# VectorE's attention and pre-scan steps a quarter of a scan unit earlier in its order

## The chip, the cores and the metric

The kernel runs on one core of a Trainium2 chip. The metric is the device time of one execution in microseconds. All the engines work from instruction queues of their own, in the order in which the program lists the instructions for each, and they wait for each other by semaphores.

## What is computed

The input is a batch of four images of 128 channels and 32 x 32 positions in float32. Four blocks follow each other, each with a group normalisation in front and a residual sum behind. Cut to its core:

```python
x = x + L0(gn(x))   # attention: 4 heads of 32, softmax over 1024 positions, projection
x = x + L1(gn(x))   # 3x3 convolution of signs, minus one of products of three signs, halved
x = x + L2(gn(x))   # 3x3 convolution of signs with ternary weights, scaled per channel
x = x + L3(gn(x))   # state-space block:
#   layer norm, W_in -> (xin, z); xc = silu(causal conv of 4 taps); dbl = xc @ W_x
#   dt = softplus(dbl[:8] @ W_dt + b_dt); h_t = exp(dt * A) * h_(t-1) + dt * B_t * x_t  (256 x 16 states)
#   y = sum over states of h_t * C_t, + xc * D; y = y * silu(z); out = y @ W_out
```

## The kernel before

The work of the whole program is one list of steps, made by `order_of_work` (L143). A step has a place (a number, in scan units), a thread, an image or a turn, and a name. The threads are S (a few setup steps), A (attention), G (everything from the first convolution to the input of the scan: the pre-scan stages) and B (the scan itself). Each engine goes through the same list and issues the instructions that are its own.

The scan (thread B) has eight turns, two halves of the positions for each of four images. A turn has 16 units. A unit is 128 rows (32 channels by 4 states) of two sets of states, and has these steps: GpSimd multiplies the scan's input (L496), ScalarE makes two decays (L701) into two PSUM banks, VectorE runs two scans (L1070) at the unit's places .0 and .5, GpSimd weighs the two states with C (L509) and TensorE sums the states of four units (L898). A decay needs the bank that the scan of the unit before has read; GpSimd's weighing needs both scans of its unit. Twice in a turn a gate (L1075, L1080, VectorE) follows, then a projection (L904).

Attention (thread A) works in quarters of 256 queries, four for an image. For the row maxima of a quarter there are 16 scores (L757, TensorE) and 16 maxima (L950, VectorE), each over 512 keys, at the places .25 and .75. A fold (six small instructions of VectorE, L965 to L975) makes three bfloat16 pieces of the negated maxima, TensorE turns them (L766) and ScalarE copies them to a row (L574). The quarter's 16 exponentials, at .0 and .5, are a score with the maximum subtracted (L774 first, then L778, TensorE) and ScalarE's exponential (L583). Products with the values and row sums follow (L794), then a normalisation (L587, L589 on ScalarE, L979 on VectorE), the projection (L803) and the residual sum (L984). The maxima of the next quarter run beside the exponentials of this one. Their scores take turns on a ring of three PSUM banks (L322 to L328): TensorE makes a new score in a bank when the user before it has been taken, by VectorE for a maximum, by ScalarE for an exponential. With maxima and exponentials alternating, an exponential's bank was a maximum's before, and the other way round.

The pre-scan stages (thread G) alternate between TensorE, ScalarE and VectorE on one PSUM bank (g_bank). VectorE's part are the products of signs (L998, L1000), the residual sums (L1004, L1009), the layer norm (L1014), the taps of the causal convolution (steps x0 and x1, L1030), a copy (L1038) and parts of the softplus (L1048 to L1055).

Attention of images 0 and 1 is ahead of the scans; from the first scan on, image j's scans run beside the attention and the pre-scan stages of later images, and after the attention of image 3 scans remain.

The order of an engine is set by `work_of(lag)` (L175): the list sorted by place, with `lag` added to every step that is not of thread B.

```python
def work_of(lag):
    return sorted(WORK, key=lambda s: s[0] + (0.0 if s[1] == "B" else lag))
```

TensorE uses a lag of 0 (L908). SyncE (L453), GpSimd (L511), ScalarE (L704) and VectorE (L1087) use `LAG = 0.3` (L78).

Of the kernel before, what the change touches and what calls it, by code (L numbers as in the profile page):

```python
# [75 lines left out]
A_BEGINS = -20.0  # L76
M_AHEAD = 3
LAG = 0.3  # L78


def unit_of(n):
# [8 lines left out]
def is_soft(step):  # L90
    return isinstance(kind(step), tuple) and kind(step)[0].startswith("soft")
# [83 lines left out]
def work_of(lag):  # L175

    return sorted(WORK, key=lambda s: s[0] + (0.0 if s[1] == "B" else lag))
# [5 lines left out]
def build(nc, x, pack, raw, out):  # L183
    scan_dram = nc.dram_tensor("scan_dram", (2, TILES, 32, 2, HALF), F32, kind="Internal").ap()
    bc_dram = nc.dram_tensor("bc_dram", (2, BC_ROWS, HALF), F32, kind="Internal").ap()
    with ExitStack() as ctx:
# [196 lines left out]
        def _(sp):  # L383
# [68 lines left out]

            for _, thread, j, step in work_of(LAG):  # L453
                if thread == "G":
                    g_step(j, step)
                if thread == "B":
                    b_step(j, step)
# [4 lines left out]
        def _(pool):  # L462
# [47 lines left out]

            for _, thread, j, step in work_of(LAG):  # L511
                if thread == "G":
                    g_step(j, step)
                if thread == "B":
                    b_step(j, step)

        @block.scalar
        def _(act):
# [15 lines left out]
            def a_step(j, step):  # L534
# [41 lines left out]
                if kind(step) == "ex":  # L576
                    _, q, kp, h = step
                    if q > 0 or kp >= 2:
                        act.wait_ge(pv_done.sem, pv_done.at(j, (q, kp - 2) if kp >= 2 else (q - 1, kp + 2)))
                    elif j > 0:  # L580
                        act.wait_ge(pv_done.sem, pv_done.at(j - 1, (QUARTERS - 1, kp + 2)))
                    act.wait_ge(ex_scored.sem, ex_scored.at(j, step[1:]))
                    act.activation(probs[:, kp % 2 * HEADS + h, :], bank_of[j, step], ACT.Exp).then_inc(ex_taken.sem, 1)  # L583
# [119 lines left out]

            for _, thread, j, step in work_of(LAG):  # L704
                if thread == "S":
# [211 lines left out]
        def _(dve):  # L917
            def setup(n):
                signs = sign1[:, :, :].rearrange("p (a b) o -> p a b o", b=3)
                first_two = pair[:, 0:12, :].rearrange("p a b -> p (a b)").rearrange("p (k o) -> p k o", k=3)  # L920
                if n == 0:
                    dve.wait_ge(par_loaded, 16)
                    dve.tensor_copy(ident_b[:, :], p("ident")).then_inc(dve_ready, 1)
                if n == 2:
                    dve.wait_ge(act_ready, 1)
                    dve.tensor_scalar(minus_a[:, :], minus_a[:, :], -1.0, None, ALU.mult).then_inc(dve_ready, 1)
                if n == 4:
                    dve.wait_ge(act_ready, 2)
                    dve.scalar_tensor_tensor(first_two, signs[:, :, 0, :], -1.0, signs[:, :, 1, :], ALU.mult,
                                             ALU.mult).then_inc(dve_ready, 1)  # L930
                if n == 5:
                    dve.wait_ge(dve_ready, 3)
                    dve.tensor_tensor(prod1[:, :, :], first_two, signs[:, :, 2, :], ALU.mult).then_inc(dve_ready, 1)
                if n == 8:
                    dve.wait_ge(act_ready, 4)
                    dve.tensor_tensor(ternary[:, :, :].rearrange("p k o -> p (k o)"), sign2[0], sign2[1],
                                      ALU.add).then_inc(dve_ready, 1)
                if n == 9:
                    dve.wait_ge(act_ready, ACT_SETUP)
                    dve.tensor_scalar(alpha[:, :], abs_sum[:, 0:1], abs_sum[:, 1:2], 0.5 / (KK * C), ALU.add,  # L940
                                      ALU.mult).then_inc(dve_ready, 1)
                if n == 10:
                    dve.wait_ge(dve_ready, 6)
                    dve.memset(soft_d, 0.0).then_inc(dve_ready, 1)
# [95 lines left out]
            def soft_step(j, step):  # L1040
                def done(ins):
                    ins.then_inc(g_dve.sem, 1)

                (part, hf), m = step
                left = xs[:, half(hf)]
                if part == "soft_b":
                    dve.wait_ge(g_act.sem, g_act.at(j, (f"exp{hf}", m)))
                    done(dve.tensor_scalar(soft_d, GB, 1.0, -1.0, ALU.add, ALU.add))  # L1048
                    dve.wait_ge(g_dve.sem, g_dve.at(j, (f"d{hf}", m)))
                    done(dve.tensor_tensor(left, GB, soft_d, ALU.subtract))  # L1050
                if part == "soft_c":
                    dve.wait_ge(g_act.sem, g_act.at(j, (f"log{hf}", m)))
                    done(dve.tensor_tensor(left, GB, left, ALU.add))
                    dve.wait_ge(g_dve.sem, g_dve.at(j, (f"c{hf}", m)))
                    done(dve.tensor_tensor(dt[:, hf, :], dt[:, hf, :], left, ALU.add))  # L1055
# [28 lines left out]
                        dve.wait_ge(stored.sem, stored.at(turn - 1, "y"))  # L1084
                    dve.tensor_tensor(y_out[:, :], YB, res[:, j % 2, half(m)], ALU.add).then_inc(y_ready.sem, 1)

            for _, thread, j, step in work_of(LAG):  # L1087
                if thread == "S":
                    setup(step)
                if thread == "A":  # L1090
                    a_step(j, step)
                if thread == "G":
                    if is_soft(step):
                        soft_step(j, step)
                    else:
                        g_step(j, step)
                if thread == "B":
                    b_step(j, step)
# [56 lines left out]
```

## Time and profile before

| what | value |
| --- | --- |
| time, median of 2 runs | 1215.8 us (1207.59 to 1224.0) |
| the profiled execution | 1216.02 us |
| its span, first to last instruction | 1214.2 us |
| TensorE (PE) matmuls | 905.2 us, 75% of the span |
| VectorE (DVE) | 677.7 us, 56% |
| GpSimd (POOL) | 634.0 us, 52% |
| ScalarE (ACT) | 517.2 us, 43% |
| mean granted TensorE clock | 0.739 |
| chain that ended last | PE 38%, DVE 16%, issue 10%, POOL 7%, ACT 5%, DMA 3% |

PEld is TensorE's weight load, which runs beside its matmuls. An instruction's L number is the line of the kernel. In a timeline a row has the start in us from the span's start, its length in us, engine, line and operation, the tiles out<-in with partitions by elements, how many instructions were merged into it, and in brackets how long the engine had been idle before it and what ended that. In a view of waits a row has who waited for whom, the total in us, how many times, and the longest. A granted clock of 1.00 is 2.4 GHz, 0.50 is 1.2 GHz, and values between are means over both.

### The profile page before, as it was taken

How to read it: one execution, taken by the hardware profiler on the slowest of the kernel's cores; microseconds unless marked ns; L12 is line 12 of the kernel's file. 1: busy time of each engine (PE TensorE's matmuls, PEld its weight loads, DVE VectorE, ACT ScalarE, POOL GpSimd, SP SyncE). 2: the span in 40 equal slices, each digit the busy share in tenths (PEclk: the TensorE clock that was granted, in tenths of full speed). 3: DMA queues.
4: the chain of work that ended last, by engine and by line, in shares of the span. 5: the costliest groups of instructions: out<-in, count | busy, mean ns of one | idle time of the engine just before them, and what ended most of it. 6: DMA issues, size and time to landing. Idle time of an engine off the chain costs nothing.

```text
span 1214.2 us, 13921 instructions
## 1 busy us (share of the span) xinstructions
PE 905.2 (75%) x4956; PEld 429.7 (35%) x4960; DVE 677.7 (56%) x879; ACT 517.2 (43%) x869; POOL 634.0 (52%) x347
## 2 busy tenths in 40 slices
PE   6999999889887989789888988787967531341223
PEld 2665654444344434344344433343422100100000
DVE  3454432444577575775586655766464565475453
ACT  2355324534453354454543445343553452352221
POOL 1000000005467564567485464467687767799796
PEclk8799887876676997778686977668577755655556
DMA  4000000012011311022112201022112202212210
GB/s 169 1 2 1 1 18 1 3 68 104 21 54 60 114 39 56 5 90 93 42 47 80 79 27 52 3 101 82 68 51 103 73 32 90 93 71 90 101 60 9
DMA packets 23860, 68.42 MB, mean 56 GB/s; under 512 B 1136, under 2 KB 1136, under 8 KB 23664
## 3 DMA queue, kind: packets, MB, share of 16 engines
q1 hardware_dynamic: 23792, 67.52, 15.0%
q8 instruction: 41, 0.67, 0.2%
q14 instruction: 27, 0.22, 0.1%
HBM read 56.51 MB, written 11.01 MB: 56 GB/s over the span
## 4 chain that ended last, share of the span: by engine, by line
PE 38%; DVE 16%; issue 10%; POOL 7%; ACT 5%; DMA 3%; POOLq 0%; SPq 0%; DVEq 0%; ACTq 0%
PE score L778 7%; PE acc L794 7%; DVE state L1070 6%; PE score L757 5%; PE y_acc L898 5%; POOL state L509 4%; DVE mx L950 2%; DMA arena<-bc_dram 2%; POOL inp L496 2%; PE g_bank L838 2%; PE score L774 2%; PE g_bank L870 2%; PE g_bank L865 2%; DVE neg_max L969 1%; PE g_bank L875 1%
## 5 line engine op out<-in xcount | busy, mean ns | idle before, releaser
L509 POOL TENSOR_TENSOR state<-state,arena 128x1024 f32<-128x1024 f32 x128 | 301.2, 2354 | 130.6 <-DVE state L1070 125.4
L496 POOL TENSOR_TENSOR inp<-arena 128x1024 f32<-128x1024 f32 x128 | 303.3, 2369 | 77.3 <-DMA arena<-scan_dram 39.0
L778 PE MATMUL score<-q_sb,k_sb 32*128 32x256 f32 x924 | 282.5, 451 | 0.0
L757 PE MATMUL score<-k_sb,q_sb 32*128 32x512 f32 x444 | 256.0, 754 | 8.2 <-ACT probs L583 6.7
L701 ACT ACTIVATE decay<-arena,minus_a 128x512 f32<-128x512 f32 x256 | 175.3, 687 | 160.8 <-DVE state L1070 112.4
L950 DVE TENSOR_REDUCE mx<-score 128x1 f32<-128x512 f32 x222 | 149.5, 679 | 153.8 <-PE score L757 135.5
L583 ACT ACTIVATE probs<-score 128x512 f32<-128x512 f32 x231 | 136.6, 593 | 211.5 <-PE score L778 211.1
L778 PEld LDWEIGHTS score<-q_sb,k_sb 32*128 32x128 f32 x924 | 200.9, 226 | 28.5 <-issue 3.0
L898 PE MATMUL y_acc<-state,par 128*32 128x512 f32 x512 | 90.6, 844 | 138.1 <-POOL state L509 138.1
L1070 DVE TENSOR_TENSOR_SCAN state<-decay,carry,inp 128x512 f32<-128x512 f32 x128 | 160.2, 1272 | 48.5 <-POOL inp L496 33.1
L1070 DVE TENSOR_TENSOR_SCAN state<-decay,inp 128x512 f32<-128x512 f32 x128 | 153.3, 1212 | 52.4 <-POOL inp L496 39.7
L479 POOL TENSOR_TENSOR dtx<-dt,xc 128x512 f32<-128x512 f32 x16 | 21.8, 1377 | 251.9 <-DVE dt L1055 251.9
L774 PE MATMUL score<-rows,ones_b 32*128 32x512 bf16 x231 | 100.8, 443 | 38.8 <-DVE mx L950 37.4
L794 PE MATMUL acc<-probs,v_t 128*32 128x256 f32 x1024 | 108.0, 504 | 4.4 <-ACT probs L583 4.4
L794 PE MATMUL acc<-probs,ones_f 128*32 128x256 f32 x1024 | 103.7, 486 | 0.0
L757 PEld LDWEIGHTS score<-k_sb,q_sb 32*128 32x128 f32 x444 | 74.9, 214 | 67.2 <-issue 62.1
L898 PEld LDWEIGHTS y_acc<-state,par 128*32 128x32 f32 x512 | 17.1, 136 | 196.5 <-issue 109.6
L507 POOL COPY carry<-state 128x2 f32<-128x2 f32 x64 | 12.9, 202 | 109.5 <-DVE state L1070 109.4
L774 PEld LDWEIGHTS score<-rows,ones_b 32*128 32x128 bf16 x231 | 21.7, 94 | 114.8 <-issue 113.2
L1030 DVE SCALAR_TENSOR_TENSOR g_bank<-raw_x,par,g_bank 128x512 f32<-128x512 f32 x48 | 36.3, 756 | 42.6 <-ACT g_bank L657 41.5
L794 PEld LDWEIGHTS acc<-probs,ones_f 128*32 128x32 f32 x1024 | 41.3, 141 | 39.5 <-issue 28.0
L794 PEld LDWEIGHTS acc<-probs,v_t 128*32 128x32 f32 x1024 | 32.4, 133 | 55.5 <-issue 43.1
(146 smaller groups left out, 902.0 us busy)
## 6 DMA issues: line engine op xcount, KB each, us to landing
arena<-scan_dram SPq DMA_DIRECT2D x64, 512.0 KB
arena<-bc_dram SPq DMA_DIRECT2D x64, 256.0 KB
scan_dram<-dt SPq DMA_DIRECT2D x8, 512.0 KB, 2.7
scan_dram<-dtx SPq DMA_DIRECT2D x8, 512.0 KB, 2.7
arena<-raw_dram SPq DMA_DIRECT2D x1, 2880.0 KB, 13.8
x_in<-x_dram SPq DMA_DIRECT2D x4, 512.0 KB, 4.6
out_dram<-y_out SPq DMA_DIRECT2D x8, 256.0 KB, 5.4
par<-pack_dram SPq DMA_DIRECT2D x1, 847.5 KB, 7.4
```

The costliest lines, as they stand in the source:

```text
L496: pool.tensor_tensor(inp[:, (turn * UNITS_B + n) % 3, :, :], rep[tile % 4][:, 1, :].unsqueeze(1).to_broadcast([128, 2, HALF]), bc[slot][:, ...
L509: pool.tensor_tensor(states, states, bc[slot][:, 1, :, :], ALU.mult).then_inc(weighted_ready.sem, 1)
L583: act.activation(probs[:, kp % 2 * HEADS + h, :], bank_of[j, step], ACT.Exp).then_inc(ex_taken.sem, 1)
L701: act.activation(decay[:, i, :], rep[tile % 4][:, 0, :], ACT.Exp, scale=minus_a[:, at:at + 1]).then_inc(decay_ready.sem, 1)
L757: pe.matmul(bank, queries[head, at:at + 128], keys[head, half(kh)], start=True, stop=True).then_inc(mx_scored.sem, 1)
L774: pe.matmul(bank, ones_b[head, :], rows[head, quarter(q)].unsqueeze(1).to_broadcast([DH, 2, QUARTER]), start=True, stop=False)
L778: last = pe.matmul(bank[:, n * QUARTER:(n + 1) * QUARTER], keys[head, at:at + 128], queries[head, quarter(q)], start=False, stop=(n == 1))
L794: last = pe.matmul(bank[head, :], ones_f[:, :] if sums else v_t[:, 2 * kp + n, head], probs[:, kp % 2 * HEADS + h, n * QUARTER:(n + 1) * Q ...
L898: last = pe.matmul(YB[t * 32:(t + 1) * 32, :], p("sum_states"), state[:, at % STATES, i, :], start=(qp == 0 and i == 0), stop=(qp == 1 and ...
L950: dve.tensor_reduce(mx[:, c, h, kh:kh + 1], bank_of[j, step], AX.X, ALU.max).then_inc(mx_taken.sem, 1)
L1030: done(dve.scalar_tensor_tensor(GB, raw_x[:, hf, k:k + HALF], p("conv_w")[:, at:at + 1], GB, ALU.mult, ALU.add))
L1070: dve.tensor_tensor_scan(state[:, at % STATES, i, :], decay[:, i, :], inp[:, at % 3, i, :], 0.0 if m == 0 else carry[:, n, i:i + 1], ALU.m ...
```

## The change

VectorE gets a lag of its own, 0.05 in place of 0.3. Nothing else differs.

```diff
 LAG = 0.3
+LAG_VECTOR = 0.05
...
-            for _, thread, j, step in work_of(LAG):
+            for _, thread, j, step in work_of(LAG_VECTOR):
                 if thread == "S":
                     setup(step)
```

What it does to VectorE's list, for a stretch of turn 2 (`max` is a maximum):

```
before: scan 2/0, scan 2/1, max, x0, fold 3, scan 3/0, max, scan 3/1, max, x1, scan 4/0, max, scan 4/1, max, norm 2, scan 5/0, max, add 2
after:  scan 2/0, max, x0, scan 2/1, fold 3, max, scan 3/0, max, scan 3/1, x1, max, scan 4/0, max, scan 4/1, norm 2, max, scan 5/0, add 2
```

Around the first gate of that turn, with three maxima named:

```
before: scan 9/0, max a, gate 0, scan 9/1, max b, scan 10/0, max c
after:  max a, scan 9/0, max b, gate 0, scan 9/1, max c
```

## Rows read from the trace of the kernel before

**Rows 1.** Busy time by stretch: length, engines in us (instructions), granted clock, DMA share, GB/s.

```profile
0.00:277.00 277.00, 253.77 (x1734) 145.11 (x1736) 110.55 (x218) 117.90 (x209) 8.03 (x14) 0.87 0.08 30
277.00:912.00 635.00, 545.52 (x2900) 257.37 (x2902) 403.03 (x497) 294.67 (x503) 384.61 (x210) 0.75 0.17 60
912.00:1214.20 302.20, 105.90 (x325) 27.19 (x324) 164.14 (x165) 104.67 (x159) 241.33 (x124) 0.60 0.19 72
405.00:441.00 36.00, 35.69 (x228) 17.51 (x231) 24.16 (x32) 18.22 (x33) 22.50 (x12) 1.00 0.25 89
575.00:600.00 25.00, 19.58 (x95) 8.50 (x87) 12.39 (x21) 12.09 (x20) 9.68 (x6) 0.59 0.09 30
```

**Rows 2.** Waits of PE, DVE and ACT, 340 to 900 us.

```profile
PE score L774 <- DVE mx L950: 30.6, 32, 3.0
...
PE score L766 <- DVE pieces L975: 25.2, 8, 6.2
...
DVE mx L950 <- PE score L757: 49.5, 35, 4.2
...
ACT probs L583 <- PE score L778: 136.4, 82, 5.4
...
ACT decay L701 <- DVE state L1070: 12.4, 14, 1.8
```

**Rows 3.** Timeline of DVE, 584 to 590 us, behind the taps.

```profile
586.83 1.22 DVE L1070 TENSOR_TENSOR_SCAN state<-decay,inp 128x512 f32<-128x512 f32 x1
...
587.97 0.67 DVE L950 TENSOR_REDUCE mx<-score 128x1 f32<-128x512 f32 x1
```

**Rows 4.** Timeline of PE, 624 to 629 and 584 to 590 us.

```profile
624.61 0.69 PE L757 MATMUL score<-k_sb,q_sb 32*128 32x512 f32 x1
...
627.91 0.37 PE L774 MATMUL score<-rows,ones_b 32*128 32x512 bf16 x1 [2.19 <-DVE mx L950]
...
588.78 0.58 PE L774 MATMUL score<-rows,ones_b 32*128 32x512 bf16 x1 [3.00 <-DVE mx L950]
```

**Rows 5.** Timeline of DVE, 624 to 641 us, from gate to fold.

```profile
624.50 0.75 DVE L1075 SCALAR_TENSOR_TENSOR y_acc<-xc,par,y_acc 128x512 f32<-128x512 f32 x1 [2.28 <-PE y_acc L898]
...
625.97 1.21 DVE L1070 TENSOR_TENSOR_SCAN state<-decay,inp 128x512 f32<-128x512 f32 x1
...
627.10 0.67 DVE L950 TENSOR_REDUCE mx<-score 128x1 f32<-128x512 f32 x1
...
640.28 0.18 DVE L975 CAST pieces<-neg_max 128x8 bf16<-128x8 f32 x1
```

**Rows 6.** Waits of PE, 361 to 378, 499 to 514, 624 to 641 us.

```profile
PE score L774 <- DVE mx L950: 2.5, 2, 2.1
...
PE score L774 <- DVE mx L950: 2.2, 1, 2.2
...
PE score L774 <- DVE mx L950: 2.6, 2, 2.2
```

**Rows 7.** Timeline of DVE, 434 to 446 us, the fold at 438 us.

```profile
436.17 1.28 DVE L1070 TENSOR_TENSOR_SCAN state<-decay,carry,inp 128x512 f32<-128x512 f32 x1
...
437.37 0.67 DVE L950 TENSOR_REDUCE mx<-score 128x1 f32<-128x512 f32 x1
...
438.34 1.65 DVE L967 CAST pieces<-neg_max 128x8 bf16<-128x8 f32 x1
...
440.02 2.27 DVE L969 TENSOR_TENSOR neg_max<-neg_max,pieces 128x8 f32<-128x8 f32 x1
```

**Rows 8.** Timeline of DVE, 570 to 579 us, the fold at 575 us.

```profile
572.71 2.34 DVE L1030 SCALAR_TENSOR_TENSOR g_bank<-raw_x,par,g_bank 128x512 f32<-128x512 f32 x3 [1.61 <-ACT g_bank L657]
...
575.37 0.17 DVE L969 TENSOR_TENSOR neg_max<-neg_max,pieces 128x8 f32<-128x8 f32 x1
```

**Rows 9.** Timeline of POOL, 434 to 446 and 564 to 582 us.

```profile
437.60 2.35 POOL L509 TENSOR_TENSOR state<-state,arena 128x1024 f32<-128x1024 f32 x1 [0.39 <-DVE state L1070]
...
579.58 0.19 POOL L507 COPY carry<-state 128x2 f32<-128x2 f32 x1 [5.67 <-DVE state L1070]
```

## The prediction

> **What bounds the kernel now.** I read the busy time by stretch first [rows 1]. It splits the run into three. Until 277 us there is attention alone: no scan has run, so no maximum can be moved past one. From 277 to 912 us attention, the pre-scan stages and the scans run together, and TensorE is the fullest engine: 545.5 of 635 us, with VectorE at 403. From 912 us only the chain of image 3 and the scans are left, and GpSimd is the fullest (241 of 302 us). The change therefore acts on the middle stretch and, less, on the end.
>
> Next I read who waits for whom in the middle stretch [rows 2]. TensorE stands still for two things that VectorE makes. The first is L774, the first matmul of an exponential's score: it waits for its bank, and the bank's user before it is a row maximum that VectorE has not taken yet (30.6 us in 32 waits). The second is L766, the turning of the folded maxima: it waits for the six small instructions of a fold (25.2 us in 8 waits, one for each quarter). The timelines then show what VectorE does at those places, below.
>
> **The change, part by part.** No instruction is added or removed, no DMA is moved, and the orders of the other four queues stay. In VectorE's order alone, attention and pre-scan steps come a quarter of a unit earlier. A maximum has its place at .25 or .75 of a unit and a scan at .0 or .5, so before the maximum of .25 stands at .55, behind the scan of .5, and after it stands at .30, ahead of it. While scans and maxima run together each maximum so passes one scan. A fold passes none (.90 becomes .65, both between two scans): the same instructions stand in front of it, but the last maximum is now ahead of the last scan and not behind it.
>
> *Maxima earlier.* In [rows 3] a maximum stands behind a scan and starts 1.14 us after it (587.97 minus 586.83); TensorE waits 3.00 us for it [rows 4]. One scan less in front is worth at most this 1.14, and nothing where the score was not ready. But 9.5 us of the 30.6 don't count. Four of the folds (two of each image) end a stretch in which VectorE works without a pause from the gate to the fold: 624.50 to 640.46 in [rows 5]. There TensorE waits for maxima (2.5, 2.2 and 2.6 us; the fourth, at 773 us, reads 2.2 again [rows 6]) and then waits for the fold in any case, so what it saves before the fold it loses at it. That leaves 26 waits with 21.1 us. Seven are over 1 us: five of them I count at 1.14, two at the 0.7 by which the score had been ready, 7.1 in all. Of the 19 short ones (9 us) a little more than half had their score ready before the scan began, 5.1 us. With 1.1 us of the same kind between 277 and 340 us that is 13.3 us off. Bounds: nothing, and all 30.6.
>
> *Folds later.* Nine folds lie behind the first scan, the eight of [rows 2] and one at 311 us. Behind a gate (four folds): the maximum now stands ahead of the gate, and VectorE would have to wait for its score, whose last matmul ends at 625.30 [rows 4], where the gate began at 624.50: 0.8 us later through the whole stretch, 3.2 in all. Behind a late last maximum (two folds, like the one at 438 us): the scan at 436.17 used the time in which the score was still being made, and the maximum followed it at 437.37 [rows 7]; after, the scan of 1.2 us comes behind the maximum, 2.4 in all. Behind a convolution step (three folds, like the one at 575 us): L1030 waits for ScalarE and starts at 572.71 [rows 8]; the scan that had long been done comes between it and the fold, 3.6 in all. Sum 9.2 us more. Bounds: nothing (the fold hidden behind other matmuls) and 9.2.
>
> *Folds longer.* In [rows 7] two of the six small instructions take 1.65 and 2.27 us, and both end with a GpSimd multiplication (437.60 plus 2.35 is 439.95, where the first ends at 439.99) [rows 9]. At 575 us GpSimd stood idle (5.67 us before 579.58 [rows 9]) and the subtraction took 0.17 us [rows 8]. With a scan right in front of the folds at 311 and 575 us GpSimd has new work just then. I count one multiplication for each, 2.35 us, since the first cast can still be through before it starts: 4.7 us more. Bounds: nothing, and both stalls for both folds, 7.2.
>
> The Trainium skill, "SBUF — State Buffer", section "Who interferes with whom", says that a VectorE instruction with two SBUF inputs, or a cast in a two-port mode, shares a port pair with GpSimd, and that the later one is blocked for the whole of the other. The trace agrees (2.27 against 0.17 us), and by the rule both folds would meet every multiplication that GpSimd has ready, the 7.2 of the bound and so 2.5 us more than I count.
>
> *What queues behind.* Behind a maximum that waits on VectorE stands a scan. For the scan wait GpSimd's weighing, which is not short of time before 912 us, and the next decay on ScalarE, with the exponentials behind it in ScalarE's queue. That cover is ScalarE's lead: it waits for scores 136.4 us in 82 waits, 1.66 us each, and for scans only 12.4 us [rows 2]. A maximum's own 0.67 us fits in it. I count nothing; were the cover gone, the second rival says what it costs.
>
> *Clock.* TensorE's granted clock is at its upper level (2.4 GHz, 1.00) from 405 to 441 us, where TensorE is busy for 35.7 of 36 us, and between the levels at 0.59 from 575 to 600 us, where it is busy for 19.6 of 25 [rows 1]. By the terms above its idle time stays nearly what it is (13.3 less, 9.2 and 4.7 more). But the idle time is in fewer pieces, and I count 3 us off; bounds nothing and 24, worked out with the first rival.
>
> *The end.* After 912 us pre-scan steps pass scans too, but nearly all of them wait for TensorE or ScalarE anyway, and GpSimd is what is full [rows 1]. I count nothing, with one or two scans of 1.2 us to either side as bounds.
>
> Sum: 1216.0 (the profiled execution) minus 13.3, plus 9.2, plus 4.7, minus 3 gives 1213.6, say 1214. The profiled execution lies at the median of the runs shown (1215.8), which themselves differ by 16 us. A change of about 2% is what a measurement of this kernel can tell from none, so this is a forecast of no change that shows.
>
> **The rivals.**
>
> *The clock recovers (faster).* Waits for maxima are what breaks up TensorE's work between folds, and without them it could stay at the upper level. At 0.75 on the mean, half of the 635 us are at the lower level, 317 us. TensorE is idle for 89.5 us there [rows 1]; 13.3 less is 15%, and 15% of 317 us at twice the speed gives back 24 us. With the folds later but not longer: 1216 minus 13.3, plus 9.2, minus 24 gives 1188. For it: 1.00 against 0.59 in [rows 1]. Against it: the fold's wait stays in every quarter. The Trainium skill, "TensorE: Matmul & The Clock Gate", section "A second HAM failure mode: psum-queue depth-cycling", says that short idle times between groups of matmuls that cycle through PSUM banks make the clock go up and down and cost throughput. By that rule this rival is the result; the trace agrees so far as its low stretches are those with waits.
>
> *Scans held back (slower).* VectorE already waits before 35 maxima, 49.5 us [rows 2], 1.4 us each. With a scan behind each such wait, and 0.67 us of the maximum, the scan comes 2.1 us later, which is over ScalarE's 1.66. If ScalarE's exponentials then come late by a scan of 1.21 us at 32 maxima, TensorE loses 39 us: 1216 minus 13.3, plus 9.2, plus 4.7, plus 39 gives 1256; with two thirds of them it is 1243. It decides where the wait for a score and the maximum together exceed ScalarE's lead. Against it: TensorE is slowest just where VectorE waits for it, and there ScalarE has time too.
>
> *The folds take it all (no gain).* If each quarter is paced by its fold, none of the 13.3 counts: 1216 plus 9.2 plus 4.7 gives 1230, within 2%.
>
> **How the numbers follow.** I give the forecast 0.52, the clock 0.22, the held scans 0.10 and the folds 0.16. The forecast's own range is 1197 (all 30.6 us off for the maxima) to 1230 (none off, and the whole stalls in the folds). For 8 in 10 the range reaches down to the clock rival and a little beyond, 1186, and up to 1236, past the folds; what is left is most of the held scans and the far end of the clock. Faster by over 2% (below 1191.7) takes most of the clock rival and a little of the forecast's own lower end: 0.21. Slower by over 2% (above 1240) is the held scans: 0.10. Within 2%: 0.69.
>
> **What would show it.** Right: TensorE's waits for maxima at L774 fall from 30.6 us to under 20, with none left behind the gates; its waits for folds at L766 rise from 25.2 to 33 or more; the folds at 311 and 575 us, which met an idle GpSimd, become longer by about one multiplication. Wrong: a granted clock of over 0.80 from the first scan to the last attention step speaks for the clock; ScalarE's waits of decays for scans well over 12.4 us, with TensorE waiting for exponentials, for the held scans; waits at L766 that do not rise would overturn the fold terms.

## The result and the profile after

The changed kernel takes 1287.5 us (median of 2 runs, 1287.4 to 1287.5) against 1215.8 before: a ratio of 1.059, with a 95% interval of 1.052 to 1.067. It is slower by some 72 us. A ratio here and below counts only those runs of a kernel that lie within 1.5% of its fastest, so it can differ a little from the quotient of the two medians.

The busy time by stretch of the kernel after; the second cut is put where the last normalisation of attention ends, at 966.0 us:

```profile
0.00:277.00 277.00, 253.80 (x1735) 146.03 (x1738) 110.29 (x217) 118.31 (x210) 8.01 (x14) 0.87 0.08 30
277.00:966.00 689.00, 572.03 (x2882) 264.87 (x2881) 418.03 (x496) 296.61 (x499) 376.40 (x206) 0.71 0.15 54
966.00:1285.60 319.60, 111.08 (x341) 28.23 (x342) 167.10 (x167) 106.16 (x161) 248.76 (x129) 0.61 0.19 71
```

Before, the same normalisation ends at 904.7 us, so the stretch with the same work is a little shorter than the middle one of [rows 1]:

```profile
277.00:904.70 627.70, 541.22 (x2882) 256.18 (x2884) 401.48 (x496) 293.44 (x502) 377.47 (x205) 0.75 0.17 60
```

The first stretch is the same. The middle one has the same 2882 matmuls and is 61.3 us longer. Half of that is TensorE standing still (689.0 less 572.0 is 117.0 us, before 86.5: 30.5 more). The other half is TensorE being slower at the same matmuls: 30.8 us more busy time, with the mean granted clock at 0.71 in place of 0.75. Another 10 us come in the stretch behind it.

The waits say what TensorE stood still for. Here are those of the kernel after, from 340 us to shortly before the end of the middle stretch, first TensorE's and then two of VectorE's and ScalarE's:

```profile
PE score L767 <- DVE pieces L976: 30.9, 6, 7.0
PE score L775 <- DVE mx L951: 19.5, 26, 2.2
PE score L758 <- ACT probs L584: 10.7, 7, 2.2
PE g_bank L871 <- ACT xc L652: 9.9, 4, 3.4
PE g_bank L882 <- DVE xs L1054: 9.8, 2, 4.9
PE y_acc L905 <- DVE y_gated L1081: 5.6, 4, 2.2
PE g_bank L866 <- ACT lnp L640: 5.1, 2, 2.6
PE g_bank L846 <- DVE triple L1001: 4.2, 2, 2.2
...
DVE mx L951 <- PE score L758: 129.1, 58, 6.8
...
ACT decay L702 <- DVE state L1071: 57.3, 47, 3.1
```

and the smaller ones of the kernel before in its stretch, beside [rows 2]:

```profile
PE g_bank L870 <- ACT xc L651: 6.7, 4, 1.9
PE g_bank L881 <- DVE xs L1053: 4.1, 3, 2.3
PE score L757 <- ACT probs L583: 1.8, 3, 1.3
...
PE g_bank L845 <- DVE triple L1000: 0.9, 1, 0.9
...
PE g_bank L865 <- ACT lnp L639: 0.5, 1, 0.5
```

(After the change every line number is one higher.) The wait at which the change works did become shorter: TensorE waits for maxima 19.5 us instead of 30.6. But most of what TensorE waits for besides became longer. Folds (L767) and products (L846) cost 5.7 and 3.3 us more; gates (L905, none before) and the softplus of the pre-scan stages (L882) 5.6 and 5.7; exponentials (L758) 8.9; ScalarE's part of the pre-scan stages (L871, L866) 3.2 and 4.6. That is 37.0 more against 11.1 less, net 25.9 of the 30.5.

Two places show how. First the fold that at 311 us had met an idle GpSimd. VectorE of the kernel after:

```profile
313.26 1.22 DVE L1071 TENSOR_TENSOR_SCAN state<-decay,inp 128x512 f32<-128x512 f32 x1
...
314.99 2.27 DVE L972 CAST pieces<-neg_max 128x8 bf16<-128x8 f32 x1
317.30 2.25 DVE L974 TENSOR_TENSOR neg_max<-neg_max,pieces 128x8 f32<-128x8 f32 x1
```

and GpSimd beside it:

```profile
314.87 2.35 POOL L510 TENSOR_TENSOR state<-state,arena 128x1024 f32<-128x1024 f32 x1
317.18 2.34 POOL L497 TENSOR_TENSOR inp<-arena 128x1024 f32<-128x1024 f32 x1
```

The scan in front of the fold releases GpSimd's weighing, and behind the weighing GpSimd goes on at once with the multiplication of the next input. One small instruction of the fold ends with the first (317.26 beside 317.22), the next with the second (319.55 beside 319.52). Two multiplications, not one, and the fold is 5.4 us long where it was 1.2.

The second place is a gate. VectorE of the kernel after:

```profile
442.04 1.27 DVE L1071 TENSOR_TENSOR_SCAN state<-decay,carry,inp 128x512 f32<-128x512 f32 x1
445.53 0.69 DVE L951 TENSOR_REDUCE mx<-score 128x1 f32<-128x512 f32 x1 [2.22 <-PE score L758]
446.14 0.75 DVE L1076 SCALAR_TENSOR_TENSOR y_acc<-xc,par,y_acc 128x512 f32<-128x512 f32 x1
```

and TensorE:

```profile
441.46 1.92 PE L899 MATMUL y_acc<-state,par 128*32 128x512 f32 x16
...
444.37 1.12 PE L758 MATMUL score<-k_sb,q_sb 32*128 32x512 f32 x2
447.67 2.47 PE L905 MATMUL y_acc<-y_gated,par 128*128 128x512 f32 x4 [2.17 <-DVE y_gated L1081]
```

The gate's sum is ready at 443.38 (441.46 plus 1.92). VectorE, idle, waits for the score of the maximum that now stands ahead of the gate; TensorE makes that score last, ending at 445.49. So the gate is 2.76 us late, and TensorE, whose next instruction is the projection (L905), stands still for 2.17 us. Before, the gate ran while that score was being made (by TensorE from 430.64 to 431.76 us), and TensorE went on to the projection without a wait. VectorE's gate and TensorE's projection of the kernel before:

```profile
429.73 0.76 DVE L1075 SCALAR_TENSOR_TENSOR y_acc<-xc,par,y_acc 128x512 f32<-128x512 f32 x1 [1.33 <-PE y_acc L898]
```

```profile
431.69 1.98 PE L904 MATMUL y_acc<-y_gated,par 128*128 128x512 f32 x4
```

### The profile page after: what moved, and what is told of

It reads as the page before. It is cut to its first block, busy times and chain, and to the rows that moved or that the text cites. A ratio compares the mean times of both kernels' runs of the same rounds, so it can differ in the third digit from the quotient of the medians.

```text
span 1285.6 us, 13921 instructions
## 1 busy us (share of the span) xinstructions
PE 936.9 (73%) x4956; PEld 439.1 (34%) x4960; DVE 695.4 (54%) x879; ACT 521.1 (41%) x869; POOL 633.2 (49%) x347
## 4 chain that ended last, share of the span: by engine, by line
PE 32%; DVE 16%; issue 11%; ACT 7%; POOL 6%; DMA 6%; SPq 1%; POOLq 0%; DVEq 0%; ACTq 0%
DVE state L1071 6%; PE score L758 5%; PE score L779 5%; PE acc L795 5%; POOL state L510 4%; PE y_acc L899 4%; DMA arena<-bc_dram 4%; PE g_bank L839 2%; PE g_bank L871 2%; PE g_bank L866 2%; DVE g_bank L1031 2%; DVE mx L951 2%; PE y_acc L905 1%; PE score L775 1%; DMA arena<-scan_dram 1%
## 5 line engine op out<-in xcount | busy, mean ns | idle before, releaser
L779 PE MATMUL score<-q_sb,k_sb 32*128 32x256 f32 x924 | 290.9, 460 | 0.0
L758 PE MATMUL score<-k_sb,q_sb 32*128 32x512 f32 x444 | 267.5, 784 | 13.8 <-ACT probs L584 13.4
L779 PEld LDWEIGHTS score<-q_sb,k_sb 32*128 32x128 f32 x924 | 206.4, 232 | 30.9 <-issue 4.1
L480 POOL TENSOR_TENSOR dtx<-dt,xc 128x512 f32<-128x512 f32 x16 | 20.9, 1323 | 251.4 <-DVE dt L1056 251.4
L775 PE MATMUL score<-rows,ones_b 32*128 32x512 bf16 x231 | 103.0, 453 | 25.7 <-DVE mx L951 25.2
L758 PEld LDWEIGHTS score<-k_sb,q_sb 32*128 32x128 f32 x444 | 77.7, 221 | 76.2 <-issue 73.9
L795 PEld LDWEIGHTS acc<-probs,v_t 128*32 128x32 f32 x1024 | 32.8, 135 | 59.1 <-issue 44.7
```

Source lines behind the costliest of these rows:

```text
L758: pe.matmul(bank, queries[head, at:at + 128], keys[head, half(kh)], start=True, stop=True).then_inc(mx_scored.sem, 1)
L775: pe.matmul(bank, ones_b[head, :], rows[head, quarter(q)].unsqueeze(1).to_broadcast([DH, 2, QUARTER]), start=True, stop=False)
L779: last = pe.matmul(bank[:, n * QUARTER:(n + 1) * QUARTER], keys[head, at:at + 128], queries[head, quarter(q)], start=False, stop=(n == 1))
L795: last = pe.matmul(bank[head, :], ones_f[:, :] if sums else v_t[:, 2 * kp + n, head], probs[:, kp % 2 * HEADS + h, n * QUARTER:(n + 1) * Q ...
```

## The experiments

Each kernel below is timed against the kernel before on the same chip. In those that move only some of the steps, VectorE's list is that of before; for each step of the scan (scan, gate, output) `old` and `new` count the other steps that stand ahead of it before and after the change, `passed` are those in between, and one line chooses:

```diff
+def vector_work():
...
+    for n, s in enumerate(before):
...
+        target = max(ahead, new if CHOSEN else old)
+        out += others[ahead:target]
+        out.append(s)
...
-            for _, thread, j, step in work_of(LAG):
+            for _, thread, j, step in vector_work():
```

Counted in the two lists, the change makes 161 steps of the scan come later: 107 scans passed by one maximum, 42 scans passed by a pre-scan step or a residual sum (some by a maximum too), 8 gates and 4 outputs.

**Maxima alone.** Every maximum that stands right behind a scan goes ahead of it (129 swaps).

```diff
+        if s[1] == "A" and kind(s[3]) == "mx" and out and out[-1][1] == "B" and kind(out[-1][3]) == "scan":
+            out.insert(len(out) - 1, s)
```

> The order of the kernel before, with each maximum that stands directly behind a scan moved ahead of that one scan (129 swaps); gates, output sums and pre-scan steps keep their places. Queue theory (VectorE stands at maxima whose score is not ready, and scans and gates stand behind): 45 to 65 us slower than before, VectorE's waits before maxima at 110 us or more from the first scan to the last attention step. Gate theory (the loss is from maxima that passed gates and from pre-scan steps): under 15 us slower. Collision theory (a scan that ends right before a fold or the products sets GpSimd to work beside VectorE's instructions with two SBUF inputs): 30 to 60 us slower, folds of 5 us instead of 1.2 at 311 and 575 us.

Measured: 1233.4 us against 1214.2, ratio 1.016 (1.013 to 1.020). The part of the change that was to bring the gain is a loss of 19 us by itself (four of the swapped scans so come to stand right ahead of a fold; the kernel of 138 scans below is without these). It fits none of the three expectations: too much for the gate theory, too little for the other two.

**The rest early, maxima late.** Lag 0.3 for maxima and setup, 0.05 for the other steps.

```diff
+        return LAG if s[1] == "S" or kind(s[3]) == "mx" else LAG_VECTOR
```

> All of the change but the maxima: pre-scan steps, folds, normalisations and residual sums at the lag of 0.05, maxima at 0.3. Queue and collision theories: within 10 us of before. Pre-scan theory (VectorE's pre-scan steps ahead of scans hold the scans): 25 us or more slower.

Measured: 1285.4 us against 1214.2, ratio 1.059 (1.056 to 1.063). This tells nothing apart: here 36 pre-scan steps pass maxima too, which the change does not do, and its first scan starts at 290.4 us, against 276.8 before and 279.1 with the change, so that much of the loss lies ahead of the scans.

**Without GpSimd's long multiplications.** Before and after, both multiplications of GpSimd over 32 columns in place of 512; the other columns of the scan's input and of the weighed states are left out.

```diff
-                    pool.tensor_tensor(states, states, bc[slot][:, 1, :, :], ALU.mult).then_inc(weighted_ready.sem, 1)
+                    pool.tensor_tensor(states[:, :, 0:32], states[:, :, 0:32], bc[slot][:, 1, :, 0:32], ALU.mult).then_inc(weighted_ready.sem, 1)
```

(and the same for L496 from the fourth unit on)

> The kernel before with GpSimd's two multiplications of a unit cut from 512 to 32 columns in each half (from the fourth unit on, so the scan's input and the weighed states are wrong in the other columns); order, semaphores and DMAs stay. Takes the collisions with GpSimd away from VectorE and ends the stretch in which GpSimd is full. Every theory: 100 us or more faster than before, mostly after the last attention step; the stretch up to there shorter by 10 to 30 us.

> The changed kernel with GpSimd's two multiplications cut in the same way (the same columns are left wrong). Queue theory: still 40 us or more slower than the kernel before with the same cut. Collision theory: under 20 us slower than it, with folds of 1.2 us in both.

Measured: before with the cut 1165.5 us, after with the cut 1201.4. The cut makes the kernel before 49 us faster, where 100 or more had been expected. The change costs 36 us, between what the two theories had expected, where GpSimd's multiplications are short, and 72 where they are long. So half of the loss goes with the multiplications; but half remains, and the waits of the second kernel's middle stretch show what it is:

```profile
ACT decay L703 <- DVE state L1072: 57.0, 49, 3.0
...
PE score L768 <- DVE pieces L977: 12.2, 4, 3.9
...
PE score L759 <- ACT probs L585: 11.1, 7, 2.5
...
PE g_bank L883 <- DVE xs L1055: 10.5, 3, 4.9
...
PE y_acc L906 <- DVE y_gated L1082: 6.6, 4, 2.2
```

Decays wait for scans, TensorE for exponentials, softplus and gates as in the whole change (in the kernel before with the cut 14.3, 6.7 and 3.0 us, and nothing for gates); only the wait for folds is less than half of the change's 33.4.

**Scans behind a maximum, scans behind a pre-scan step, all scans.**

```diff
+        target = max(ahead, new if passed and (name == "scan" and all(is_max(o) for o in passed)) else old)
```

```diff
+        target = max(ahead, new if passed and (name == "scan" and not all(is_max(o) for o in passed)) else old)
```

```diff
+        target = max(ahead, new if passed and (name == "scan") else old)
```

> Only the 107 scans that the change puts behind one maximum and nothing else are put there; the other 54 steps of the scan thread that it moves (42 scans behind a pre-scan or other attention step, 8 gates, 4 output sums) stay as before. Pre-scan theory (the loss comes from scans that now stand behind a pre-scan step which waits for TensorE or ScalarE): 5 to 20 us slower than before. Collision theory (the loss comes from a scan right before a fold or the products): 10 to 25 us. Even theory (every moved scan costs the same): 45 us.

> Only the 42 scans that the change puts behind a pre-scan step (or the residual sum, once), with the maximum between them where there is one. Pre-scan theory: 35 to 60 us slower than before. Collision theory: 15 to 30 us. Even theory: 19 us.

> The change without its 12 gates and output sums: the 107 and the 42 scans together. If the gates cost nothing: 70 us slower than before, as the change. If TensorE's projection waiting for a gate that stands behind a maximum costs what the trace shows (5.6 us of waits at the projection and what follows): 55 to 65 us.

Measured against 1211.3: 1236.3 (1.020, 1.017 to 1.023), 1238.5 (1.023, 1.018 to 1.028) and 1261.2 (1.039, 1.033 to 1.045). So 25, 27 and 50 us: they add up, and 22 of the 72 are left for the gates and outputs. All scans had been expected to lose 55 us or more.

**The scans ahead of folds and products, and the others.** Of the 149 scans, 11 come to stand right ahead of a fold (9) or of the products of signs (2). The first kernel moves these, the second the other 138.

```diff
+        target = max(ahead, new if passed and (name == "scan" and len(others) > new and kind(others[new][3]) in ("fold", "products")) else old)
```

> Only the 11 scans that the change puts right in front of a fold (9) or of the products of signs (2). Collision theory: 25 to 40 us slower than before, with folds of about 5 us and products of about 5 us in all of them. Pre-scan theory: under 15 us. Even theory: 5 us.

> The 149 scans of the change without the 11 that come right before a fold or the products. If the folds' collisions with GpSimd are a part of their own (27 us of the 47): 15 to 25 us slower than before. If late scans cost wherever they stand: 40 us or more.

Measured: the 11 scans 1238.0 against 1211.3 (1.022, 1.018 to 1.025), the other 138 scans 1236.4 against 1211.8 (1.020, 1.014 to 1.025): 27 and 25 us, together the 50 of all scans. Eleven steps cost as much as 138. The lines of VectorE for the small instructions of the nine folds and for the products show it (busy time and mean ns of one); before, in the middle stretch:

```profile
L969 DVE TENSOR_TENSOR neg_max<-neg_max,pieces 128x8 f32<-128x8 f32 x9 | 14.0, 1554 | 0.3
L967 DVE CAST pieces<-neg_max 128x8 bf16<-128x8 f32 x9 | 10.3, 1140 | 0.3
...
L971 DVE CAST pieces<-neg_max 128x8 bf16<-128x8 f32 x9 | 5.9, 650 | 0.3
L1000 DVE TENSOR_TENSOR triple<-pair,padded 128x1024 bf16<-128x1024 bf16 x2 | 3.4, 1704 | 0.1
L998 DVE TENSOR_TENSOR pair<-padded 128x1024 bf16<-128x1024 bf16 x2 | 2.3, 1134 | 2.9 <-ACT padded L604 2.9
```

with the 11 scans moved:

```profile
L1014 DVE CAST pieces<-neg_max 128x8 bf16<-128x8 f32 x9 | 20.4, 2267 | 0.3
L1016 DVE TENSOR_TENSOR neg_max<-neg_max,pieces 128x8 f32<-128x8 f32 x9 | 9.8, 1087 | 0.3
L1012 DVE TENSOR_TENSOR neg_max<-neg_max,pieces 128x8 f32<-128x8 f32 x9 | 9.7, 1082 | 0.3
...
L1041 DVE TENSOR_TENSOR pair<-padded 128x1024 bf16<-128x1024 bf16 x2 | 5.6, 2777 | 1.1 <-ACT padded L647 1.1
L1043 DVE TENSOR_TENSOR triple<-pair,padded 128x1024 bf16<-128x1024 bf16 x2 | 5.4, 2716 | 0.1
L1018 DVE CAST pieces<-neg_max 128x8 bf16<-128x8 f32 x9 | 3.7, 410 | 0.3
```

With the casts and subtractions not shown, which keep their undisturbed 0.17 to 0.19 us (3.2 us in sum before, 1.7 here), the folds' five lines sum to 33.4 us before and 45.3 with the 11 scans moved, the products' two to 5.7 and 11.0: 17.2 us more on VectorE. TensorE's waits for folds (25.2 us before) and products (0.9) rise by as much, 17.8:

```profile
PE score L809 <- DVE pieces L1018: 39.4, 9, 7.0
...
PE g_bank L888 <- DVE triple L1043: 4.5, 2, 2.2
```

The middle stretch of this kernel (to the same normalisation, at 927.7 us) shows that TensorE also slowed down, with 550.1 us for the 2882 matmuls that took 541.2 before:

```profile
277.00:927.70 650.70, 550.09 (x2882) 260.27 (x2881) 413.19 (x495) 293.12 (x500) 376.66 (x205) 0.74 0.16 58
```

The others are another kind. With the 138 scans moved, in the middle stretch, decays wait for scans 58.4 us and TensorE for exponentials 10.7, where the same stretch before has 14.6 and 4.1:

```profile
ACT decay L744 <- DVE state L1113: 58.4, 50, 3.1
...
PE score L817 <- DVE mx L993: 18.6, 30, 2.1
...
PE score L800 <- ACT probs L626: 10.7, 7, 2.2
```

The wait for maxima has its fall here (33.8 to 18.6 us), and the kernel is slower all the same. Its profile says where. Of its 25 us 7 are lost ahead of the first scan (image 1's second residual sum is 7.1 us late), in a stage in which the order is that of the kernel before; 2.5 more by the first scan itself, which now stands behind a maximum; 7 are lost behind the last normalisation (316.4 us against 309.5); and from its first scan at 286.4 us to that normalisation TensorE stands still for 94.4 us, 8 more than before, while its matmuls take the 541.4 us of before:

```profile
286.43:922.50 636.07, 541.67 (x2874) 256.59 (x2875) 407.41 (x496) 295.38 (x497) 376.62 (x205) 0.75 0.16 59
```

**The 11 scans with short multiplications.** The kernel of the 11 scans with the cut of GpSimd's multiplications.

> The 11 scans right before folds and products again, now with GpSimd's two multiplications cut to 32 columns (the same columns are left wrong as before). If these 11 scans cost their 27 us by setting GpSimd to work beside the fold: within 8 us of the kernel before with the same cut (1165.5). If they cost it by standing in VectorE's queue: 15 us or more above it.

Measured: 1164.8 us (1156.7 to 1175.9), where the kernel before with that cut took 1165.5 (1161.6 to 1169.4). Of the 27 us nothing is left that these runs could show, and TensorE's wait for folds is 9.8 us against 7.5. So the 11 scans cost by GpSimd's long multiplications; what they cost by standing ahead of the fold with their own 1.2 us is at most a few us.

**Folds first.** The converse: in the kernel before, the last scan ahead of each of the nine folds goes behind the fold, and so also behind the maximum (and in five places the pre-scan step) that stood between.

```diff
+        target = max(ahead, folds[0] + 1 if name == "scan" and last else old)
```

> The kernel before with the last scan in front of each of the nine folds put behind the fold, so that its unit's weighing on GpSimd starts after the fold. Collision theory: folds of 1.2 to 2.5 us instead of 5, 10 to 25 us faster than before. Queue theory (only the order against the scores counts): within 5 us of before.

Measured: 1203.4 us (1187.3 to 1209.0) against 1211.8, ratio 0.984 (0.975 to 0.993). It is a small gain, 8 us by the medians and 19 by the ratio, where 10 to 25 had been expected, and two of the four runs lie among those of the kernel before. The fold at 575 us is as short as it was, and the one of [rows 7], which took 2.27 us for its subtraction, now has:

```profile
434.67 0.17 DVE L1015 TENSOR_TENSOR neg_max<-neg_max,pieces 128x8 f32<-128x8 f32 x1
```

In the whole middle stretch TensorE waits 2.7 us for folds, before 25.2:

```profile
PE score L812 <- DVE pieces L1021: 2.7, 2, 1.8
```

**Gates late.** The 8 gates and 4 outputs go behind the maximum, and the 12 scans right behind them with them.

```diff
+        target = max(ahead, new if name in ("gate", "out") else old)
```

> Only the 8 gates and 4 output sums are put behind the maximum that the change puts ahead of them, with the 12 scans right behind them, which then stand behind one more maximum. If the parts of the change add up (the change cost 72 us, without the gates 47): 15 to 30 us slower than before. If the gates matter only together with late scans: under 8 us.

Measured: 1255.3 us against 1211.8, ratio 1.036 (1.031 to 1.041), 44 us alone, where 22 were left of the whole and 15 to 30 had been expected. TensorE's two waits are those of the whole change:

```profile
PE g_bank L924 <- DVE xs L1096: 9.8, 2, 4.9
...
PE y_acc L947 <- DVE y_gated L1123: 6.6, 4, 2.2
```

Of the 44, part is not of the gates by their place: in its profile image 1's second residual sum, ahead of the first scan, is already 11.7 us late (279.1 against 267.4), in a stage in which the order is that of the kernel before. So the profile leaves some 28 us behind it (39.4 less 11.7). From the first scan to the last normalisation TensorE stands still 10.8 us more than before and takes 19.1 us more for its matmuls:

```profile
289.28:947.10 657.82, 560.57 (x2882) 261.93 (x2880) 398.33 (x496) 292.68 (x499) 377.35 (x205) 0.73 0.16 57
```

Read so in their profiles, from the first scan to the last normalisation, the three parts nearly add up to the whole. TensorE's idle time grows by 14.1 us with the 11 scans, 7.9 with the other 138 and 10.8 with the gates, 32.8 in sum (the change: 30.5); its matmuls take 8.7, 0.2 and 19.1 us more, 28.0 in sum (the change: 28.5).

**Gates late with short multiplications, and only the scans behind the gates.** The second keeps gates and outputs in place and moves only the 12 scans.

```diff
+        target = max(ahead, pending, old)
+        pending = new if name in ("gate", "out") else 0
```

> The 24 moves around the gates (8 gates and 4 outputs behind a maximum, 12 scans behind the maximum after them) with GpSimd's two multiplications cut to 32 columns, which leaves the scan's inputs and the weighed states of the other columns wrong. The kernel before with that cut took 1165.5 us; with whole multiplications the 24 moves cost 44 us. Theory: the gate is late for TensorE's projection, which stands in front of everything TensorE does next, and that has nothing to do with GpSimd: 30 us or more remain, 1195 to 1215. Rival, collisions: the gate's two instructions over 512 columns and the scan behind them now meet GpSimd's multiplications, and without these nothing is left, as with the scans ahead of the folds: 1160 to 1175. Between the two, 1175 to 1195, both have a part.

> Only the 12 scans that stand right behind a gate or an output go behind the next maximum; the gates and outputs keep their place. Theory: it is the late gate that costs, and 12 scans behind one maximum each cost what such scans cost elsewhere (107 of them 24 us, so about 3 us): 1210 to 1222. Rival: the scan behind the gate is the one that hurts, since the gate has already held it up and GpSimd, ScalarE's next decay and the exponentials behind that wait for it: 1235 to 1258, most of the 44 us.

Measured: the 12 scans alone 1212.5 us against 1213.0, ratio 1.000 (0.996 to 1.004): they cost nothing, so it is the gates' and outputs' own place. Without long multiplications the late gates take 1195.8 us, 30 more than the 1165.5, but the four runs lie between 1173.9 and 1212.7, so 8 to 47 us remain, and the low end is within the rival's range. Its profile, of the slowest run, has TensorE's two waits as without the cut, 10.5 us for the softplus and 6.6 for the gates (3.0 and none in the kernel before with the cut). So the waits come from the order, and GpSimd's multiplications are not needed for them; how much of the 44 us is left without them these runs do not settle.

## Why the prediction was wrong

The forecast of 1214 us, and its range to 1236, missed by the 72 us that the kernel lost. Term by term:

*Maxima earlier* (minus 13.3): the wait fell as said, 30.6 to 19.5 us, in the range of under 20. But it is no gain at the end: maxima alone cost 19 us, and the 138 scans with the full fall cost 25. The step that failed here is that a shorter wait was booked as shorter time, while the scan that stood ahead had been put at nothing. "None left behind the gates" was wrong too: from the gates at 373, 524 and 669 us to their folds 2.4, 0.6 and 2.5 us remain, about what [rows 6] had.

*What queues behind* (nothing): this failed. ScalarE's 1.66 us for each wait are a mean; at 47 decays the scan came later than that cover lasted. Decays' waits for scans rose from 12.4 to 57.3 us, and ScalarE's lateness reached TensorE at exponentials (1.8 to 10.7) and at pre-scan steps (6.7 to 9.9, 0.5 to 5.1). This is the mechanism of the rival "Scans held back", at less than its price of 39: the 138 scans cost 25 us, some 18 of them behind the stage ahead of the first scan, and in their profile the clock of the middle stretch is not lower. That the held scans cause these 18 is read from the waits; no run removed the waits alone.

*Folds longer* (4.7) was mis-sized: the term is 17.3 us of VectorE's time (folds 33.4 to 45.4, products 5.7 to 11.0), and 27 of the kernel's. Three errors went in. Two multiplications, not one, meet a fold, since the weighing that the scan releases is followed at once by the next input's (at 383 and 678 us by two shorter ones, L480): the folds at 311 and 575 us grew by 4.2 us each in these lines, 8.3 in sum, which is over the bound of 7.2. All nine folds are held up so; the seven that had met some before (4.3 to 5.2 us long, after 5.3 to 5.4) add 3.7. And the two products of signs, ahead of which a scan comes to stand just as ahead of a fold, were not counted: 1.45 us of them became 5.5 at 411 us, and TensorE, which made 181 matmuls at a granted clock of 0.94 in the 29 us from the products on (401 us) before, made 155 at 0.88 in as long a time (from 411 us) after.

The Trainium skill, "SBUF — State Buffer", section "Who interferes with whom", says that whichever of VectorE and GpSimd issues first holds the shared ports for its whole instruction and the other fully blocks. By that rule both multiplications count, which the trace at 314 us bears out (2.27 and 2.25 us); the prediction named that reading and priced it at 7.2, for two folds alone and as a bound.

*Folds later* (9.2): the wait at L766 rose as said, 25.2 to 30.9 us from 340 us on and to 33.4 over the whole middle stretch, but not for this reason. Without long multiplications the 11 scans cost nothing that shows, and the wait for folds rises by only 2.3 us, so the 1.2 us of a scan ahead of a fold was at most a small loss; and 0.8 for each gate left out what the gate itself holds up.

*Gates*: they had no term of their own. The prediction saw that the maximum would stand ahead of the gate and that VectorE would wait there, and followed this only to the fold. The projection behind the gate stands in TensorE's queue ahead of all else, as the gate does in VectorE's. Taken as what the whole loses beyond all scans, they cost 22 us; alone 44, some 28 of them behind the stage ahead of the first scan. In the profile of the late gates the larger part is slower matmuls, 19.1 us beside 10.8 of idle time (in the change, L905 and L882 wait 11.3 us more). That the clock fell because of these waits fits the profile, but no run separates the two.

*Clock* (minus 3): wrong in sign. There was more idle time, not less, and the granted clock fell to 0.71 from 0.75; 30.8 us of the loss are matmuls at the lower clock. "The clock recovers" fails with it.

*The end* (nothing): 10 us were lost behind the last normalisation, more than its one or two scans. The profiles of the parts place them: behind the last normalisation the scans behind a pre-scan step leave 317.9 us and all scans 314.9, where the kernel before has 309.5, the scans behind a maximum 309.3 and the late gates 306.5. So the loss comes where pre-scan steps pass scans, which the prediction put at nothing; by which wait stays open.

## What to carry to other kernels

In engines that work in order, a step moved ahead of another is a delay for the other, and its price is not its own duration but the wait that it brings along: ask of every passed step who stands still while it waits, the matrix engine's queue first. Where two engines can block each other, look at what releases the second: a scan put ahead of six tiny instructions set GpSimd off just as they began, and behind them it did not. And a wait that falls is evidence of time only when the sum of all the waits falls too.

## What the runs showed that was not expected

The loss of TensorE's clock was about as large as the loss by waiting: 30.8 us of slower matmuls beside 30.5 us of idle time. And one stage differs between profiles though its order does not: from 150 to 277 us, before any moved step, the granted clock was 0.82 in the profile of the kernel before and in most others, 0.77 in those of the maxima alone and of the 138 scans, and 0.73 in both with late gates. The one with late gates and long multiplications did 590 matmuls in that stage, the kernel before 666. (The kernel with the rest early, whose order differs there, has 0.73 too.) Why is open. It puts the profiles apart by up to 14 us before the first scan. Of the runs that were not profiled it is not known whether they lost the same, so a median does not take it out: 19, 25 and 44 us for these kernels may be too high by up to 7, 7 and 12.
